# Feature-major layout by TensorE transposes in place of DMA transposes, with feature halves swapping order

## The edit

All transposes are done by TensorE into PSUM and evicted by ScalarE; SyncE issues no DMA transpose. In phase one they stand between the two gates, in the four banks that the first gate filled first; in phase two between the first two products. In phase one the two halves of the features (banks 0 to 3 and 4 to 7) change places from stage to stage and from chunk to chunk; in phase two the output groups of the last two products run 4 to 7, then 0 to 3, in all chunks but the last. The scan runs over 8·r·(−log a) instead of r, so the two exponentials need no scale per feature and are done over 2048 elements at once; a floor in bf16 on VectorE replaces the minimum in f32. The order of work of the last chunk of phase one and the first of phase two is changed on all engines.

```diff
+def side(c, i):
+    return (c + i) % 2
+def order(c):
+    return [4 * side(c, i) + j for i in range(2) for j in range(4)]
+def nth(c, m):                       # how many of the semaphore's counts when bank m is done
+    return 8 * c + (m + 4 * (c % 2)) % 8 + 1
+def groups(c):
+    return [4, 5, 6, 7, 0, 1, 2, 3] if c < LAST else list(range(8))
+def tiles(c):
+    return [2, 3, 0, 1] if c < LAST else [0, 1, 2, 3]
 # SyncE
-            def transpose_t1(c):
-                for s in range(SUB):
-                    on.wait_ge("ln1", SUB * c + s + 1)
-                    on.wait_ge("pc", 8 * c)
-                    on.wait_ge("hl1", c)
-                    sp.dma_start_transpose(ln1F[:, :, HALO + s * 128:HALO + (s + 1) * 128], ln1[:, s, :]
-                                           ).then_inc(S["tr1%d" % s], 16)
-            def transpose_t3(c):
...
 # TensorE, shared
+            def transpose(src, s, b):
+                for j in range(KC):
+                    mm = pe.transpose(tbank(b)[:, j * 128:(j + 1) * 128],
+                                      src[:, s, j * 128:(j + 1) * 128], ident[:, :])
+                return mm
 # TensorE, phase one
-                for m in range(KC):
+                for m in order(c):
                     on.wait_ge("w_wr%d" % (m // 4), 16)
                     if c >= 2:
-                        on.wait_ge("oe", SUB * (c - 2) + m // 2 + 1)
+                        on.wait_ge("oe", (nth(c - 2, m) + 1) // 2)
                     gate(c, "wr", "pr", m)
-                for m in range(KC):
+                for s in range(SUB):
+                    b = 4 * side(c, 0) + s
+                    on.wait_ge("sgr", nth(c, b))
+                    if c < LAST:
+                        on.wait_ge("ln1", SUB * (c + 1) + s + 1)
+                        transpose(ln1, s, b).then_inc(S["pt1"], 1)
+                    else:
+                        on.wait_ge("n3", s + 1)
+                        transpose(n3, s, b).then_inc(S["pt3"], 1)
+                for m in order(c + 1):
...
                     gate(c, "wi", "pi", m)
                 if c < LAST:
-                    transposed("tr1", c + 1)
-                    for p in range(NSET):
-                        on.wait_ge("sgi", 8 * c + R * (p + 1))
-                        conv(p, 0, CH, True)
+                    on.wait_ge("ev1", SUB * (c + 2))
+                    on.wait_ge("hl1", c + 1)
+                    for m in order(c + 1)[::R]:
+                        on.wait_ge("sgi", nth_i(c, m + R - 1))
+                        conv(m // R, 0, CH, True)
                 if c >= 1:
                     on.wait_ge("w_ow", 16)
                     on.wait_ge("hb", 2 * c)
-                    for j in range(8):
+                    for j in order(c - 1):
...
                         token_group(hb, ow, "po", j)
 # TensorE, phase two, after the first product (chunk 0: after the last output projection)
+                if 1 <= c < LAST:
+                    for s in range(SUB):
+                        on.wait_ge("rl", 4 * c + s // 2 + 1)
+                        on.wait_ge("n3", SUB * (c + 1) + s + 1)
+                        transpose(n3, s, s).then_inc(S["pt3"], 1)
...
-                for j in range(8):
+                for j in groups(c) if c >= 1 else range(8):
                     on.wait_ge("rl", 4 * c + j // 2 + 1)
+                    if 1 <= c < LAST and j < SUB:
+                        on.wait_ge("ev3", SUB * (c + 1) + j + 1)
                     token_group(xr_of[c % 2], fr, "pf", j)
 # ScalarE
-                a.activation(r16[:, m, :], bank(m), AF.Sigmoid, bias=col(V_WRB, m), scale=1.0
+                a.activation(ub[:, m, 1:CH + 1], bank(m), AF.Sigmoid, bias=col(V_WRB, m), scale=1.0
                              ).then_inc(S["sgr"], 1)
-            def exp_s(c, m):
-                on.wait_ge("uc", 2 * c + m // 4 + 1)
-                a.activation(ub[:, m, 1:CH + 1], r16[:, m, :], AF.Exp, bias=0.0,
-                             scale=lcol[:, 1, m:m + 1]).then_inc(S["es"], 1)
+            def exp_s(c, hf):
+                on.wait_ge("uc", nth_half(c, hf))
+                on.wait_ge("fl", nth_half(c, hf))
+                fs = slice(4 * hf, 4 * hf + 4)
+                a.activation(ub[:, fs, 1:CH + 1], r16[:, fs, :], AF.Exp, bias=0.0, scale=-2.0
+                             ).then_inc(S["es"], 1)
...
+            def evict_t1(c, s):
+                on.wait_ge("pt1", SUB * c + s + 1)
+                on.wait_ge("pc", 8 * c)
+                on.wait_ge("hl1", c)
+                a.activation(ln1F[:, 0:KC, HALO + s * 128:HALO + (s + 1) * 128], tbank(4 * side(c - 1, 0) + s),
+                             AF.Copy, bias=0.0, scale=1.0).then_inc(S["ev1"], 1)
+            def evict_t3(c, s):
...
 # VectorE
-            def scan_r(c, m):
-                on.wait_ge("sgr", 8 * c + m + 1)
-                v.tensor_single_scalar(r16[:, m, :], r16[:, m, :], lcol[:, 2, m:m + 1], ALU.min
-                                       ).then_inc(S["cl"], 1)
+            def scan_w(c, m):
+                on.wait_ge("sgr", nth(c, m))
+                if c >= 1:
+                    on.wait_ge("es", 2 * c)
+                v.tensor_scalar(r16[:, m, :], ub[:, m, 1:CH + 1], lcol[:, 0, m:m + 1], -LOG_CLIP,
+                                ALU.mult, ALU.min).then_inc(S["cl"], 1)
...
+            def floor_w(c, hf):
+                on.wait_ge("us", nth(c, 4 * hf + 3))
+                v.tensor_single_scalar(r16[:, 4 * hf:4 * hf + 4, :], r16[:, 4 * hf:4 * hf + 4, :], W_MIN, ALU.max
+                                       ).then_inc(S["fl"], 1)
-            def min_s(c, hf):
-                on.wait_ge("es", 8 * c + 4 * hf + 4)
-                v.tensor_single_scalar(ub[:, 4 * hf:4 * hf + 4, 1:CH + 1],
-                                       ub[:, 4 * hf:4 * hf + 4, 1:CH + 1], 1.0 - 1e-6, ALU.min
-                                       ).then_inc(S["mn"], 1)
 # VectorE, the loop of phase one
                 if c >= 1:
-                    if c == LAST:
+                    for i in range(2):
+                        mul_u(c - 1, side(c - 1, i))
+                        for m in order(c - 1)[4 * i:4 * i + 4]:
+                            scan_h(c - 1, m)
+                    carry_h(c - 1)
+                    if c == LAST - 1:
                         for s in range(SUB):
-                            norm3(0, s)
-                    for hf in range(2):
-                        mul_u(c - 1, hf)
-                    for m in range(KC):
-                        scan_h(c - 1, m)
-                    carry_h(c - 1)
-                    if c == LAST:
-                        shift_diff(0)
+                            add_x2(0, s)
...
 # VectorE, the first chunk of phase two
+                    for s in range(SUB):
+                        add_x2(1, s)
                     for hf in range(2):
                         square_k(0, hf)
                     for s in range(SUB):
-                        add_x2(1, s)
-                    for s in range(SUB):
                         norm3(1, s)
+                    shift_diff(1)
+                    mix_k(1)
+                    for j in groups(0):
+                        evict_v(0, j)
+                    mix_r(1)
+                    halo_f(1)
                     for s in range(SUB):
                         mul_q(2, s)
+                    for s in range(SUB):
+                        add_x2(2, s)
+                    continue
```

More of the change, by code:

```diff
@@ L83, in build_nc @@
         vecs = sb("vecs_sb", [128, NV], F32)
-        lcol = sb("lcol", [128, 4, KC], F32)
+        lcol = sb("lcol", [128, 3, KC], F32)
+        cap = sb("cap", [128, 1], F32)
         constvals = [LN_EPS, 1.0, 1.0 / D]
@@ L478, in transpose_first @@
                     on.wait_ge("ev1", s - 1)
[L479 to L482, removed]
+                transpose(ln1, s, 6 + s % 2).then_inc(S["pt1"], 1)
             transpose_first(0)
@@ L545, in tensor_program @@
                         token_group(hb, ow, "po", j)
+                    for s in range(SUB):
+                        on.wait_ge("oe", SUB * LAST + s // 2 + 1)
+                        on.wait_ge("n3", SUB + s + 1)
+                        transpose(n3, s, s).then_inc(S["pt3"], 1)
                     on.wait_ge("w_fva", 16)
                     on.wait_ge("ka", 2)
-                    for j in range(8):
+                    for j in groups(0):
                         on.wait_ge("oe", SUB * LAST + j // 2 + 1)
+                        if j < SUB:
+                            on.wait_ge("ev3", SUB + j + 1)
                         fv_half(0, j, 0)
                     on.wait_ge("w_fvb", 16)
-                    for j in range(8):
+                    for j in groups(0):
                         fv_half(0, j, 1).then_inc(S["pv"], 1)
@@ L556, in tensor_program @@
                     on.wait_ge("ka", 2 * (c + 1))
-                    for j in range(8):
-                        on.wait_ge("sgf", 4 * c + j // 2 + 1)
```

(186 more changed lines are left out.)

298 lines of the change are left out of this document (132 added, 166 removed).

## The program it belongs to

```python
# x: (8, 4096, 1024) float32; two residual blocks, each x + layernorm(f(layernorm(x)))
def attn(x):                                    # x is already layer-normed
    x_conv = causal_depthwise_conv(x, conv_weight, conv_bias)        # 4 taps
    r_t = sigmoid(x_conv @ Wr_w.T + Wr_b)
    i_t = sigmoid(x_conv @ Wi_w.T + Wi_b)
    a_t = sigmoid(log_a) ** (8.0 * r_t)
    b_t = sqrt(clip(1.0 - a_t * a_t, 1e-06)) * (i_t * x_conv)
    log_A = clip(cumsum(log(clip(a_t, 1e-07)), axis=1), -80.0)
    h = exp(log_A) * cumsum(b_t * exp(-log_A), axis=1)               # along the tokens
    return rmsnorm(h @ out_w.T) * norm_w
def ffn(x):
    x_prev = shift(x, 1)                                             # the token before
    xr, xk = mu_r * x + (1 - mu_r) * x_prev, mu_k * x + (1 - mu_k) * x_prev
    return sigmoid(xr @ W_r.T) * (square(relu(xk @ W_k.T)) @ W_v.T)
```

## Where the time went without the edit

| what | value |
|---|---|
| time, median of 3 runs | 816.56 us (815.86 to 829.63) |
| the profiled execution | 815.08 us |
| its slowest core (core 6), first to last instruction | 813.5 us |
| spans of the 8 cores | 805.8 to 813.5 us |
| TensorE busy (matmul) | 745.3 us, 92% |
| VectorE busy | 632.5 us, 78% |
| ScalarE busy | 565.7 us, 70% |
| GpSimd busy | 219.5 us, 27% |
| mean granted TensorE clock, core 6 / core 0 | 0.928 / 0.967 |
| chain that ended last, by engine | PE 48%, DVE 20%, issue 15%, ACT 9%, DMA 4% |

### Its profile

One profiled execution on the slowest core, in us unless ns is written; L12 is line 12 of the kernel. 1 busy time (PEld: TensorE's weight loads), 2 busy tenths in 40 slices (PEclk: granted clock), 3 DMA queues, 4 the chain that ended last, 5 costly groups with the idle time before them and its releaser, 6 DMA issues.

```text
span 813.5 us, 12420 instructions; the slowest of 8 cores (805.8 to 813.5 us)
## 1 busy us (share of the span) xinstructions
PE 745.3 (92%) x3680; PEld 335.9 (41%) x3744; DVE 632.5 (78%) x926; ACT 565.7 (70%) x794; POOL 219.5 (27%) x422
## 2 busy tenths in 40 slices
PE   5797989898999979998979969999999999999994
PEld 4443434343444434443434424344444444444442
DVE  5658997979989997995989596786768778686624
ACT  4568777897978889788868647586763748554434
POOL 3101000010100103001000157374554737543413
PEclk8798999999999989999989988888888899999998
DMA  7998509057170533528965946466382645705112
GB/s 164 201 206 168 117 1 259 1 132 232 26 233 2 170 89 85 175 65 229 158 171 139 289 143 167 143 146 217 104 230 81 141 171 139 224 1 156 53 52 104
DMA packets 94851, 113.58 MB, mean 140 GB/s; under 512 B 65856, under 2 KB 69952, under 8 KB 94784
## 3 DMA queue, kind: packets, MB, share of 16 engines
q1 hardware_dynamic: 86448, 100.20, 42.7%
q0 software_dynamic: 8336, 12.58, 10.4%
HBM read 76.06 MB, written 33.55 MB: 135 GB/s over the span
## 4 chain that ended last, share of the span: by engine, by line
PE 48%; DVE 20%; issue 15%; ACT 9%; DMA 4%; POOL 3%; DVEq 1%; ACTq 0%; POOLq 0%; SPq 0%
PE PS L447 31%; PE PS L533 13%; DVE gb L905 7%; DMA w_a<-wr 3%; PE PS L420 3%; DVE dq L874 3%; ACT gb L609 2%; DVE ub L866 2%; DVE r L860 2%; ACT dq L617 2%; ACT junk L573 2%; DVE bnst L841 1%; ACT tb L588 1%; POOL tmp L283 1%; DMA xin<-x 1%
## 5 line engine op out<-in xcount | busy, mean ns | idle before, releaser
L533 PE MATMUL PS<-xc,w_a 128*128 128x512 bf16 x502 | 124.6, 411 | 13.1 <-DVE ob L997 7.1
L420 PE MATMUL PS<-xc,w_a 128*128 128x512 bf16 x502 | 115.3, 389 | 7.6 <-ACT xc L596 6.6
L447 PE MATMUL PS<-w_c,hb 128*128 128x512 bf16 x497 | 113.1, 385 | 7.8 <-ACT xc L596 6.3
L420 PE MATMUL PS<-xc,w_b 128*128 128x512 bf16 x504 | 113.2, 383 | 4.3 <-ACT r L581 3.8
L866 DVE TENSOR_TENSOR_SCAN ub<-r,ub,lcol 128x512 f32<-128x512 bf16 x64 | 82.2, 1284 | 7.5 <-DVE r L860 1.7
L533 PEld LDWEIGHTS PS<-xc,w_a 128*128 128x128 bf16 x512 | 53.1, 104 | 83.6 <-issue 51.7
L420 PEld LDWEIGHTS PS<-xc,w_a 128*128 128x128 bf16 x512 | 51.0, 100 | 70.7 <-issue 13.5
L573 ACT ACTIVATE junk<-ob 128x1024 bf16<-128x1024 f32 x32 | 33.5, 1047 | 66.3 <-DVE ob L997 66.2
L447 PEld LDWEIGHTS PS<-w_c,hb 128*128 128x128 bf16 x512 | 50.1, 99 | 71.2 <-issue 14.6
L420 PEld LDWEIGHTS PS<-xc,w_b 128*128 128x128 bf16 x512 | 50.1, 99 | 66.5 <-issue 8.3
L294 POOL TENSOR_SCALAR tmp<-mv 128x2 f32<-128x2 f32 x16 | 8.0, 501 | 256.9 <-DVE mv L844 256.7
(11 more groups left out here) (128 smaller groups left out, 1231.6 us busy)
## 6 DMA issues: line engine op xcount, KB each, us to landing
xin<-x SPq DMA_DIRECT2D x44, 512.0 KB, 7.0
qt<-y SPq DMA_DIRECT2D x32, 512.0 KB, 4.5
y<-ob SPq DMA_DIRECT2D x31, 512.0 KB, 4.0
y<-ob SPq DMA_DIRECT2D x7, 2048.0 KB, 11.9
ub<-x SPq DMA_DIRECT2D x12, 512.0 KB, 6.9
gb<-x SPq DMA_DIRECT2D x8, 512.0 KB, 9.3
w_a<-wr POOLq DMA_DIRECT2D x2, 1024.0 KB, 21.2
w_b<-wi POOLq DMA_DIRECT2D x2, 1024.0 KB, 30.2
```

Source lines behind the costliest of these rows:

```text
L420: mm = pe.matmul(bank(m), wsb[name][:, k, m * 128:(m + 1) * 128], xc[:, k, :], start=(k == 0), stop=(k == KC - 1))
L447: mm = pe.matmul(bank(j), act[:, k, s * 128:(s + 1) * 128], rhs(k)[:, half * 512:(half + 1) * 512], start=(k == 0), stop=(k == KC - 1))
L533: mm = pe.matmul(bank(m), wsb["fk"][:, k, m * 128:(m + 1) * 128], xk[:, k, :], start=(k == 0), stop=(k == KC - 1))
```

## A guess before measuring

The prediction took TensorE to bound the kernel where the change acts. It summed 33 us added for transposes and 32 us returned from idle time to 816 us, between 797 and 836, with chance 0.50 for within 2%.

## Timing with the edit

Run time went up by 2.6%.

The changed kernel takes 837.1 us: the ratio to the kernel before is 1.0255, with a 95% interval of 1.0226 to 1.0285, so it is 2.5% slower.

What follows compares the result with a forecast made beforehand.

Steps and rivals of the forecast that it cites:

- Transposes, 29 to 43 us, 33 taken: On TensorE, 15 added sets of 32 transposes, 1.9 to 2.9 us each, add 29 to 43 us, taken as 33.
- The lower bound of the prediction: 1.9 us per set at full clock, if TensorE ran the lead-in's 3.8 us set at its lower clock level throughout.
- Steady phase one, 15 us returned: Swapped halves let TensorE work in long-emptied banks, returning about 15 of 18 us idle over 300 us of steady first phase.
- Phase two, 8 us returned: Core 0, at a clock of 0.96, idles 9 us in 120 in phase two; perhaps 8 us return over the phase.
- The change of phases, 9 of 15.8 us returned: Between phases one and two, the reordered work may return 9 of TensorE's 15.8 us idle.
- Taking them off the DMA queues frees little by itself.: At the gaps around the change of phases no DMA transpose ends a long wait, so removing them gains little.
- the case of its upper end: Phase two pays each set in full on a core whose TensorE is already 99% busy; kernel ends near 835 us.

## Review

### Why the prediction was wrong

The prediction was no change that matters, 816 us between 797 and 836, by a sum of 33 us added and 32 returned. Measured were 837.1 us. The main cause is not in that sum at all: two new stalls of TensorE, one in the opening (up to the second token chunk, 17.8 us lost) and one in the second chunk of phase two (14.3 us lost). With the third chunk's loads and the load of the output projection's weight held back, and the order of the first chunk of phase two mended, the kernel took 1.0033 of the time before instead of 1.0255: 2.2 of the 2.55 points go with the two stalls. Two steps failed, the last two below: the new order at the change of phases, counted as a gain, and the DMA transposes, whose removal was put at next to nothing.

- **Transposes, 29 to 43 us, 33 taken.** Right in kind, a little high: in the steady part a set of 32 takes 1.79 us of TensorE (581.19 to 582.98 us), 27 us for 15. The lower bound of the prediction, half the time of the lead-in, was the better one, and the trace before held it: the clock of 0.75 that the prediction took is the mean of the first 25 us, but from 13 to 23 us, where all 32 transposes ran, it was 0.50, the lower level. Done twice, the sets made the kernel 16 us slower (one run), so they are paid in full only where nothing else makes TensorE wait. The Trainium skill ("TensorE: Matmul & The Clock Gate", "Back-to-back issue gap") gives N / 2.4 + 2.5 ns as the gap of a single warm matmul of N columns, and says that a sustained stream of 128 columns comes to 81 ns each. The trace's stream of 32 agrees with the formula, 56 ns each, and not with the 81.
- **Steady phase one, 15 us returned.** Right: from the second chunk to phase two the time is 345.7 us after 346.3, with seven sets (12.5 us) in it, so 13 us came back. The exponentials paid for only part of the evictions there: from 120 to 360 us ScalarE was busy 212.5 us instead of 200.8, with five sets of evictions in it (19 us).
- **Phase two, 8 us returned.** Too low: the last six chunks took 280.2 us before and 268.2 after, with five sets (9 us) in them, so 21 us came back. After, TensorE is never idle there and its granted clock is 1.0 (2.4 GHz). Before, core 6 was 99% busy at a granted clock of 0.8 in part of this stretch, and core 0, at nearly full clock, waited for the relu of the first product, up to 3.6 us at a time. Why core 6 ran at the lower clock stays open.
- **The change of phases, 9 of 15.8 us returned.** This step failed. The new order was taken for an improvement without following what each queue holds. It lost: the first two chunks of phase two took 134.9 us instead of 117.9, two sets (3.6 us) included. GpSimd makes the four statistics of the first chunk's outputs before the scale that the third chunk's rows wait for, and ScalarE's relu and TensorE's transposes queue behind those rows; TensorE stood 19.7 us. With the scale made first, and ScalarE's and VectorE's work on those rows moved forward, every transpose still on TensorE, that wait fell to 5.2 us and the kernel from a ratio of 1.0255 to 1.0131. Doing only that set by DMA again gained nothing (a ratio of 1.0258), because the relu was held up too.
- **"Taking them off the DMA queues frees little by itself."** This step failed too, in the opening: it freed the next loads to start too early. The four DMA transposes had held the third chunk's loads back to 53.1 us; without them these start at 28.8 us and share the DMA engines with the gates' weights. The second gate then starts at 58.5 instead of 46.0 us. With these loads and that of the output projection's weight held until the second gate's weight has landed, it starts at 50.2 us and the kernel takes 1.0145 of the time before, 1.1 points less. Holding the output projection's weight alone gained nothing (836.9 us), which points to the third chunk's loads; those alone were not held in any run. The Trainium skill ("DMA: Bandwidth & Descriptors", "Issuing engines are not separate DMA queues") says that transfers from SyncE and GpSimd run on the same 16 engines and interleave; the trace agrees: the loads are SyncE's and the weights GpSimd's, and the second gate's weight took 36.3 us from issue to landing instead of 30.2.

Put together with what was measured: 27 us for the sets, 13 returned in phase one and 21 in phase two, but 13 lost at the change of phases where 9 were to come back, and 16 in the opening (without their sets), where nothing was expected; that is the 22.1 us by which the slowest core took longer.

About 9 us of the opening's loss remained with the loads held. Candidates seen in the trace are the second gate now beginning with the half of its weight that is issued last (a wait of 3.4 us was left), and VectorE, which takes a product of the second gate ahead of work that is ready and stands 16.8 us; behind it TensorE waits 4.2 us for ScalarE. Neither was tried alone. Nor was a 9.3 us wait of TensorE for the first relu of phase two, which is new and stands in every run of the changed order.

The range reached to 836 us, one short of the measured time, but that is chance: the case of its upper end was the price of the sets in phase two, and there the last six chunks became 12 us shorter with their sets in them.

### What to carry to other kernels

When an instruction that waits is taken out of a queue, ask what stood behind it: the transposes had timed the next loads, and without them a transfer that nobody needed yet took bandwidth from one that TensorE was about to wait for. Where the order of several engines is rewritten, follow one late chain through all queues before counting on the idle time to shrink; two engines that wait for the same chain hide each other, and removing one wait then shows nothing. A kernel can be busier in every steady stretch and slower as a whole, so compare the starts of the stages before the shares.

### What the runs showed of the hardware

In a steady stream, 64 matmuls of 512 columns take 13.81 us from start to start (216 ns each) and the 32 transposes of 128 columns behind them 1.79 us (56 ns each), at a granted clock of 1.0 (core 2, after):

```profile
567.38 13.98 PE L576 MATMUL PS<-xc,w_a 128*128 128x512 bf16 x64
581.19 1.95 PE L470 MATMUL PS<-ident,ln 128*128 128x128 bf16 x32
582.98 13.98 PE L478 MATMUL PS<-w_b,r 128*128 128x512 bf16 x64
```

The weight load of a transpose shows 102 ns by itself (the mean of 512), so loads overlap. In the lead-in of the kernel before, 32 such transposes had been busy for 3.8 us, about twice as long; from 13 to 23 us, where they ran, the granted clock was 0.50 (core 6; columns as in the windows above):

```profile
13.00:23.00 10.00, 6.63 (x80) 5.53 (x80) 7.41 (x17) 3.60 (x4) 3.04 (x5) 0.50 1.02 178
```
